# x loaded twice, once by columns, with denser fillers around the routing and the last tile added by parts, in a routed expert kernel

**Trace summary.** One profiled execution on the slowest core, in us unless ns is written; L12 is line 12 of the kernel. 1 busy time (PEld: TensorE's weight loads), 2 busy tenths in 40 slices (PEclk: granted clock), 3 DMA queues, 4 the chain that ended last, 5 costly groups with the idle time before them and its releaser, 6 DMA issues.

```text
span 106.7 us, 2546 instructions
## 1 busy us (share of the span) xinstructions
PE 93.4 (88%) x839; PEld 88.7 (83%) x839; DVE 58.2 (55%) x175; ACT 43.1 (40%) x123; POOL 59.8 (56%) x74
## 2 busy tenths in 40 slices
PE   0448999788899879999899999999999999999950
PEld 0428897548799769999799999999999999999950
DVE  5677989979694213378943355522333333343771
ACT  3168834079774104333123335555433333334300
POOL 7647940481151777777777732777677775331110
PEclk9999999975599999999999999999999999999999
DMA  2891999915305364899997759877877663006405
GB/s 61 223 377 45 289 412 395 416 71 131 93 14 183 63 223 123 186 326 383 287 329 278 224 109 215 299 246 240 266 233 249 215 221 129 22 17 226 174 0 197
DMA packets 7941, 21.84 MB, mean 205 GB/s; under 512 B 1542, under 2 KB 2442, under 8 KB 7801
## 3 DMA queue, kind: packets, MB, share of 16 engines
q1 hardware_dynamic: 6009, 18.72, 50.2%
q0 software_dynamic: 1344, 2.50, 10.8%
q10 hardware_dynamic: 576, 0.46, 1.6%
HBM read 18.53 MB, written 3.41 MB: 206 GB/s over the span
## 4 chain that ended last, share of the span: by engine, by line
PE 71%; DVE 16%; issue 5%; DMA 3%; ACT 1%; POOLq 1%; POOL 0%; DVEq 0%
PE ps_g L985 20%; PE ps_u L994 18%; PE ps_out L1010 17%; PE ps_x L968 5%; DMA tok<-tok_d,get_at 3%; PE ps_out L972 2%; DVE x_h L617 2%; DVE stats L562 2%; PE ps_x L849 1%; DVE x L624 1%; PE ps_u L863 1%; DVE x_sb L835 1%; PE ps_out L891 1%; DVE mix L580 1%; PE ps_g L882 1%
## 5 line engine op out<-in xcount | busy, mean ns | idle before, releaser
L416 POOL DMA_INDIRECT tok<-tok_d,get_at x21 | 21.9, 1045 | 9.8 <-issue 6.1
L425 POOL DMA_INDIRECT y_d<-y_sb,put_at x20 | 20.1, 1006 | 11.9 <-issue 5.2
L985 PE MATMUL ps_g<-tok_t,w_ring 128*128 128x128 f32 x184 | 25.1, 280 | 1.2 <-DVE tok_t L668 1.2
L1010 PE MATMUL ps_out<-wd_all,hid_t 128*128 (+1 forms) x184 | 24.4, 276 | 0.5 <-ACT y_sb L515 0.5
L985 PEld LDWEIGHTS ps_g<-tok_t,w_ring 128*128 128x128 f32 x184 | 22.8, 195 | 2.0 <-DVE tok_t L668 1.8
L994 PE MATMUL ps_u<-tok_t,w_ring 128*128 128x128 f32 x184 | 24.3, 275 | 0.0
L668 DVE COPY tok_t<-ps_out 128x128 f32<-128x128 f32 x21 | 6.1, 291 | 33.3 <-PE ps_out L972 33.3
L1010 PEld LDWEIGHTS ps_out<-wd_all,hid_t 128*128 128x128 f32 x184 | 22.4, 192 | 0.6 <-DVE hid_t L745 0.6
L994 PEld LDWEIGHTS ps_u<-tok_t,w_ring 128*128 128x128 f32 x184 | 22.4, 192 | 0.0
L494 ACT ACTIVATE relu_g<-ps_g 128x512 f32<-128x512 f32 x23 | 13.7, 596 | 15.7 <-PE ps_g L985 15.7
L745 DVE TENSOR_TENSOR hid_t<-relu_g,ps_u 128x512 f32<-128x512 f32 x23 | 15.6, 678 | 2.9 <-PE ps_u L994 2.9
(11 more groups left out here) (153 smaller groups left out, 118.6 us busy)
## 6 DMA issues: line engine op xcount, KB each, us to landing
w_ring<-w_gate_up SPq DMA_DIRECT2D x23, 512.0 KB, 5.2
wd_all<-w_down SPq DMA_DIRECT2D x1, 2048.0 KB, 7.8
ctx_sb<-ctx_rows SPq DMA_DIRECT2D x2, 512.0 KB, 5.5
y_d<-zeros SPq DMA_DIRECT2D x4, 256.0 KB, 5.8
y_back<-y_d SPq DMA_DIRECT2D x2, 512.0 KB, 4.0
x_sb<-x_rows SPq DMA_DIRECT2D x2, 256.0 KB, 6.2
tok_d<-xr SPq DMA_DIRECT2D x2, 256.0 KB, 3.1
tok<-tok_d,get_at POOLq DMA_INDIRECT x21, 5.2
```

The lines of the kernel that those rows point to most:

```text
L416: nc.gpsimd.indirect_dma_start(out=tok[:, j, :], out_offset=None, in_=tok_d, in_offset=bass.IndirectOffsetOnAxis(ap=get_at[:, j:j + 1], ax ...
L425: nc.gpsimd.indirect_dma_start(out=y_d, out_offset=bass.IndirectOffsetOnAxis(ap=put_at[:, j:j + 1], axis=0), in_=y_sb[:, j, :], in_offset= ...
L985: last = nc.tensor.matmul(ps_g[j % 2][:, c * P:(c + 1) * P], w_ring[:, j % RING, c * P:(c + 1) * P], tok_t[:, j % 3, :], start=True, stop= ...
L1010: last = nc.tensor.matmul(ps_out[1][:, 0:D], hid_t[:, j % 2, c * P:(c + 1) * P], wd[:, c * D:(c + 1) * D], start=(c == 0), stop=(c == FC - 1))
```

**Old kernel.**

| what | value |
|---|---|
| median of 3 runs | 108.99 us (108.87 to 110.26) |
| the profiled execution's own time | 108.44 us |
| its span | 106.7 us |
| mean granted clock of TensorE | 0.968 |
| TensorE busy | 93.4 us (88%) |
| VectorE busy | 58.2 us (55%) |
| ScalarE busy | 43.1 us (40%) |
| GpSimd busy | 59.8 us (56%) |
| first projection result used, by VectorE (x_h) | at 13.73 us |
| first gather of tokens asked for | at 33.57 us |
| last expert matmul of the loop ends | at 100.0 us |

**Computes.**

```python
h  = rmsnorm(layernorm(x), g_res) @ W_in.T + b_in
hp = rmsnorm(ctx, g_init)[..., :128]              # 8 sequences x 120 patches
# scan over the patches: s[p] = exp(-dt) * s[p-1] + exp(-0.001) * hp[p]
depool = associative_scan(...)
plug = clip(cumsum(boundary_mask) - 1, 0, 119)    # patch seen by each token
x = x + depool[plug] + h

xt = layernorm(x).reshape(1024, 128)
scores = softmax(xt @ Wr.T)                       # 8 experts
k_scores, k_ids = top_k(scores, 2)
k_w = k_scores / (k_scores.sum(-1) + eps)
h = relu(xt @ Wg[e].T) * (xt @ Wu[e].T)           # 512 wide, for each expert
out = sum over the two chosen e of k_w * (h @ Wd[e].T)
x = x + out
```

**Patch.** x is stored a second time by columns on the host and loaded into the tile that the turned x had; the eight turns on TensorE and the two copies on ScalarE go. VectorE adds projection and depooled part half by half. The router's weights are repeated eight times, so that the logits' matmuls have 64 columns instead of 8, of which the first 8 are read. The fillers are 2, 5, 3 and 3 instead of 2, 3, 2 and 1. The weights' split on VectorE is spread over three tiles, what follows it comes two tiles later, and 11 tiles instead of 9 are scaled afterwards. The last tile's matmuls go part by part instead of sequence by sequence.

```diff
--- before.py
+++ after.py
@@ -35,7 +35,7 @@
 DIRECT = 2
 
 LATE = 3
-PLAIN = 9
+PLAIN = 11
 PARTS = 3
 MORE = T // P - 1
 RING = 4
@@ -43,7 +43,9 @@
 RMS_EPS = 1e-5
 F32_EPS = float(np.finfo(np.float32).eps)
 LOW = -3.0e38
-WARM = (2, 3, 2, 1)
+WARM = (2, 5, 3, 3)
+
+WIDE = 8
 
 
 A_WIN, A_GINIT, A_ROUTER, A_GRES, A_ALL = 0, 128, 256, 264, 265
@@ -51,7 +53,7 @@
 C_DESC, C_STEP, C_TILE, C_COL, C_CODE, C_BASE, C_SKIP, C_ROW, C_ALL = 0, 8, 15, 38, 166, 182, 190, 198, 199
 
 
-def build(nc, x_rows, ctx_rows, mask_t, params, decays, consts, bias, w_gate_up, w_down, out):
+def build(nc, x_rows, x_cols, ctx_rows, mask_t, params, decays, consts, bias, w_gate_up, w_down, out):
     with ExitStack() as stack:
         def sb(name, shape, dt=F32):
             return stack.enter_context(nc.sbuf_tensor(name, shape, dt))
@@ -95,7 +97,7 @@
         seq_cols = sb("seq_cols", [PL, B, B], BF16)
         w_in_g = sb("w_in_g", [P, D])
         w_in_c = sb("w_in_c", [P, D])
-        w_rt_c = sb("w_rt_c", [P, E])
+        w_rt_c = sb("w_rt_c", [P, WIDE * E])
         half_neg = sb("half_neg", [P, 8])
         mask_i = sb("mask_i", [PL, B], I32)
         mask_f = sb("mask_f", [PL, B])
@@ -227,8 +229,7 @@
         mix_ready = sem("mix_ready")
         var_ready = sem("var_ready")
         rstd_ready = sem("rstd_ready")
-        xt_ps = sem("xt_ps")
-        xt_ready = sem("xt_ready")
+        xt_in = [sem(f"xt_in{h}") for h in range(HALVES)]
         proj_ps = sem("proj_ps")
         xh_ready = sem("xh_ready")
         depool_ps = sem("depool_ps")
@@ -293,6 +294,8 @@
             for h in range(HALVES):
                 sp.dma_start(ctx_sb[:, seqs(h), :], cv[:, seqs(h), :]).then_inc(ctx_half[h], 16)
             for h in range(HALVES):
+                sp.dma_start(x_t[:, cols(h)], x_cols[:, cols(h)]).then_inc(xt_in[h], 16)
+            for h in range(HALVES):
                 sp.dma_start(x_sb[:, seqs(h), :], xv[:, seqs(h), :]).then_inc(x_in[h], 16)
             sp.dma_start(con[:], consts).then_inc(con_in, 16)
             sp.dma_start(patch[PL:PL + 1, :, :].rearrange("a b d -> a (b d)"), bias).then_inc(bias_in, 16)
@@ -451,16 +454,13 @@
             act.wait_ge(winc_ps, 1)
             nc.scalar.activation(w_in_c[:], ps_out[1][:, 0:D], ACT.Copy).then_inc(winc_ready, 1)
             act.wait_ge(rtc_ps, 1)
-            nc.scalar.activation(w_rt_c[:], ps_out[0][:, 0:E], ACT.Copy).then_inc(rtc_ready, 1)
-            def copy_xt(h):
-                act.wait_ge(xt_ps, h + 1)
-                nc.scalar.activation(x_t[:, cols(h)], ps_x[h][:], ACT.Copy).then_inc(xt_ready, 1)
-
+            nc.scalar.activation(w_rt_c[:].rearrange("p (r e) -> p r e", r=WIDE),
+                                 ps_out[0][:, 0:E].rearrange("p (r e) -> p r e", r=1).to_broadcast([P, WIDE, E]),
+                                 ACT.Copy).then_inc(rtc_ready, 1)
             act.wait_ge(decay_in, 16)
             nc.scalar.activation(decay_hi[:], decay[0:PL, 0:PL], ACT.Copy).then_inc(decay_ready, 1)
             squares(0)
             squares(1)
-            copy_xt(0)
 
             def scale_mix(h):
 
@@ -473,7 +473,6 @@
                 last.then_inc(mix_ready, 1)
 
             scale_mix(0)
-            copy_xt(1)
             scale_mix(1)
             for h in range(HALVES):
                 act.wait_ge(x1t_ps, h + 1)
@@ -626,10 +625,9 @@
                                         ).then_inc(x1_ready, 1)
                 dve.wait_ge(x1_ready, h + 1)
 
-            add_projection(0)
-            add_projection(1)
-            add_depooled(0)
-            add_depooled(1)
+            for h in range(HALVES):
+                add_projection(h)
+                add_depooled(h)
             at0 = row_stats(x1, 1, 0)
             at1 = row_stats(x1, 1, 1)
             moments(1, 0, at0)
@@ -641,7 +639,7 @@
                 return v.rearrange("p (b a) -> p b a", a=1).to_broadcast([P, B, E])
 
 
-            logits = ps_x[1][:, 0:B * E].rearrange("p (b e) -> p b e", b=B)
+            logits = ps_x[1][:].rearrange("p (b r e) -> p b r e", b=B, r=WIDE)[:, :, 0, :]
             dve.wait_ge(logits_ps, 1)
             chain(nc.vector.reduce_max(top[:, 0, :], logits, AX_X))
             nc.vector.tensor_tensor(lgm[:], logits, wide(top[:, 0, :]), ALU.subtract).then_inc(lgm_ready, 1)
@@ -756,7 +754,7 @@
                 chain(nc.vector.reciprocal(weight[:, 0, :], den[:]))
                 nc.vector.tensor_tensor(weight[:, 1, :], ex2[:], weight[:, 0, :], ALU.mult).then_inc(weight_ready, 1)
 
-            def split_weights():
+            def split_top():
 
 
                 dve.wait_ge(in_tile_ready, 1)
@@ -765,8 +763,14 @@
                     choice_weight[:], in_tile[:],
                     weight[:].rearrange("p k (b a) -> p (k b) a", a=1).to_broadcast([P, KB, NT]), ALU.mult))
                 chain(nc.vector.tensor_copy(weight_part[:, :, 0, :], choice_weight[:]))
+
+            def split_mid():
+
                 chain(nc.vector.tensor_tensor(rest1[:], choice_weight[:], weight_part[:, :, 0, :], ALU.subtract))
                 chain(nc.vector.tensor_copy(weight_part[:, :, 1, :], rest1[:]))
+
+            def split_low():
+
                 chain(nc.vector.tensor_tensor(rest2[:], rest1[:], weight_part[:, :, 1, :], ALU.subtract))
                 nc.vector.tensor_copy(weight_part[:, :, 2, :], rest2[:]).then_inc(part_ready, 1)
 
@@ -811,13 +815,17 @@
                 if j == 3:
                     weigh_choices()
                 if j == 4:
-                    split_weights()
+                    split_top()
                 if j == 5:
+                    split_mid()
+                if j == 6:
+                    split_low()
+                if j == 7:
                     late_slots()
-                if j == 7:
+                if j == 9:
                     sum_parts()
-                if 8 <= j < 8 + LATE:
-                    match_tokens(j - 8)
+                if 10 <= j < 10 + LATE:
+                    match_tokens(j - 10)
                 if NT - LATE <= j < NT - 1:
                     take_top(j - (NT - LATE))
 
@@ -864,10 +872,6 @@
                                         start=(b == 0), stop=(b == B - 1))
             last.then_inc(count_ready, 1)
 
-            def turn_x(h):
-                pe.wait_ge(x_in[h], 16)
-                transpose_half(x_sb, ps_x[h], h, xt_ps)
-
             def mix_decays(h):
                 pe.wait_ge(decay_ready, 2)
                 pe.wait_ge(pick_ready, h + 1)
@@ -876,7 +880,7 @@
                                  ).then_inc(mix_ps, 1)
 
             def project(h):
-                pe.wait_ge(xt_ready, h + 1)
+                pe.wait_ge(xt_in[h], 16)
                 for j in range(HB):
                     b = h * HB + j
                     last = nc.tensor.matmul(ps_g[h][:, j * D:(j + 1) * D], x_t[:, b * S:(b + 1) * S], w_in_c[:],
@@ -891,10 +895,8 @@
                     last = nc.tensor.matmul(ps_out[h][0:PL, j * S:(j + 1) * S], seq_rows[:, h * HB + j, :], plug_b[:],
                                             start=True, stop=True)
                 last.then_inc(plug_bc, 1)
-            turn_x(0)
             mix_decays(0)
             mix_decays(1)
-            turn_x(1)
             project(0)
             project(1)
             pe.wait_ge(bias_in, 16)
@@ -918,7 +920,8 @@
             for h in range(HALVES):
                 pe.wait_ge(x1t_ready, h + 1)
                 for j in range(h * HB, (h + 1) * HB):
-                    last = nc.tensor.matmul(ps_x[1][:, j * E:(j + 1) * E], x1_t[:, j * S:(j + 1) * S], w_rt_c[:],
+                    last = nc.tensor.matmul(ps_x[1][:, j * WIDE * E:(j + 1) * WIDE * E],
+                                            x1_t[:, j * S:(j + 1) * S], w_rt_c[:],
                                             start=True, stop=True)
             last.then_inc(logits_ps, 1)
             keep_clock(WARM[1])
@@ -1031,17 +1034,35 @@
                 pe.wait_ge(low_ready, at + 1)
                 for b in range(B):
                     for c in range(PARTS):
-                        last = nc.tensor.matmul(ps_x[b // HB][:, (b % HB) * D:(b % HB + 1) * D],
-                                                slot_token[:, at, b * S:(b + 1) * S], y_part[:, at, c, :],
-                                                start=(at == 0 and b % HB == 0 and c == 0),
-                                                stop=(at == LATE - 1 and c == PARTS - 1), skip_group_check=True)
-                    if at == LATE - 1 and b % HB == HB - 1:
+                        add_part(at, b, c)
+
+            def add_part(at, b, c):
+
+                return nc.tensor.matmul(ps_x[b // HB][:, (b % HB) * D:(b % HB + 1) * D],
+                                        slot_token[:, at, b * S:(b + 1) * S], y_part[:, at, c, :],
+                                        start=(at == 0 and b % HB == 0 and c == 0),
+                                        stop=(at == LATE - 1 and c == PARTS - 1), skip_group_check=True)
+
```

(19 more changed lines are left out.)

**Forecast.** It took TensorE alone to bound the expert loop, so savings ahead reach the end. Front 0.25, clock 1.55, loop 0.6 and end 0.3 sum to 2.7 us, thus 106.3 us, range 105.3 to 108.4.

**Outcome.** New time over old: 1.0225, so slower.

The changed kernel takes 111.87 us (median of 5 runs) against 109.12 us before: a ratio of 1.0225, 95% interval 1.0153 to 1.0296. It is slower than the kernel before; whether by more than 2% the interval leaves open. The ratio leaves out the changed kernel's slowest execution, 113.28 us, which the median of five contains. The profiled execution took 111.56 us, with a span of 109.8 us; TensorE's mean granted clock rose from 0.968 to 0.989 all the same.

What follows compares the result with a forecast made beforehand.

Steps and rivals of the forecast that it cites:

- What is saved ahead of the loop reaches the end: Whole kernel: waits run through TensorE and VectorE, the expert loop is bound by TensorE alone, so front savings reach the end.
- Turns gone, 0.25 us won: Front: x's eight turns leave TensorE; GpSimd's first power and VectorE's adds limit the gain to 0.25 us.
- Clock kept through the routing, 1.55 us: Routing, half speed before from about 22.6 to 28.7 us: full clock saves 1.55 us; 6 in 10 to hold.
- the copy of the picks: Routing on VectorE: reached when the slots are done, at 27.23 instead of 28.15 us, a gain of 0.9 us.
- the first gate matmuls: Routing, TensorE: 0.89 instead of 1.54 us if the clock holds, a gain of 0.65 us.
- Wider logits cost nothing: Router logits on TensorE: their 16 passes take as long as 128-column ones, so no added time.
- Weights split over three tiles, 0.6 us: Expert loop: the one wait, for VectorE's splitting of the weights, with gate matmuls drawn out to 1.16, goes; 0.6 us.
- Last tile by parts, 0.3 us: End: the last tile's matmuls wait for the lowest part; by parts the first half is complete about 0.3 us earlier.
- The strongest way to a slower time: Front: clock falls earlier, stretching transposes, logits and fillers by some 3 us, to about 111 us; slower by over 2% 0.04.

**Why the prediction was wrong.**

The prediction was 106.3 us, faster by 2.7; measured were 111.87 us, slower by 2.25% (1.53 to 2.96%). The main cause is a step that it never took: it put the 20 scatters of tile results on GpSimd at nothing. The kernel copies the results of its first tiles before their weights are known, multiplies them by the weights later, and only then can GpSimd scatter them to DRAM. The change does so for 11 instead of 9 tiles, and begins with the multiplying at the twelfth tile instead of the tenth; the first scatter waits for the first of these. It went from 65.94 to 71.36 us. From there they follow back to back, mostly every 1.29 us; 25.5 us pass from the first to the last, which was issued at 96.83 instead of 93.42, the read-back asked for at 99.10 instead of 95.66 us, and VectorE's last sums wait for that. With 10 tiles instead of 11, all else of the change kept, the kernel took 109.19 us, the time of the kernel before (ratio 1.0006, 0.9978 to 1.0034). The kernel before with 11 tiles and nothing else took 113.58 us (ratio 1.0386). Both directions show the same cause. With it taken away the rest of the change together gained nothing, where 2.7 us were forecast.

Point by point, as the prediction had it:

- "What is saved ahead of the loop reaches the end, since TensorE alone binds it." Wrong twice. At the back, GpSimd's scatters became the binding chain. At the front, the second gather of tokens is a limit of its own: with the turns put back unread, the gathers' places were ready 1.2 us earlier, the gather took 5.10 us, and the fourth tile began at 39.83 instead of 39.90 us. With a competing 512 KB transfer held back as well it still took 4.29 us and landed at 39.07. In all four runs with an early x1 it landed 1.12 to 1.15 us after the end of a 16 KB packet of the instruction queue; where that packet fell elsewhere the second gather took 3.6 us.
- Turns gone, 0.25 us won. Wrong sign: x1 was complete 1.64 us later, at 18.86 instead of 17.22 us. The step took the projection at its old duration and removed the work in front of it. TensorE then stood for 0.51 us ahead of the matmuls with the decays, and the 16 projection instructions ran at half the rate, 3.41 us. With the turns put back they took 1.79, with two plain fillers in the gap 2.20 us. This loss did not reach the end either: the kernel with 10 tiles had it and was level with the kernel before. Nor did the new order of the adds help: with the turns back VectorE still ended x1 only at 17.69, since on the chain the second half's adds (1.14 us) come after the first half's sum, and that waits for TensorE's depooled part until 15.02 us.
- Clock kept through the routing, 1.55 us. It was kept, and the total came out near: from the end of x1 to the end of get_at it was 16.33 us before (17.22 to 33.55) and 14.80 after (18.86 to 33.66), 1.53 us less. The terms did not come out so well: the copy of the picks came 1.06 us earlier behind x1, where 0.9 were forecast, and the first gate matmuls took 1.16 us and not 0.89, a gain of 0.38 instead of 0.65. In the kernel before they take 1.16 us behind a wait even at the full clock, at 38.64 and 52.36 us; and the clock there was back only after 29 us, not at 28.7. Wider logits cost nothing, as forecast (their 16 passes took 1.95 us before and 1.96 after); whether they or the fillers kept the clock was not tried apart. The gain was used up by the slow projection: get_at, the places for the gathers, came at the same time as before.
- Weights split over three tiles, 0.6 us. The wait is gone from 52 us. But ahead of the ninth tile's down projection, behind the matmuls that sum the slots' weights, a pause of 0.15 us and matmuls drawn out to 1.15 instead of 0.89 us appeared, 0.41 us together. About 0.2 us were left. What makes the pause was not tried.
- Last tile by parts, 0.3 us. Not seen, because the end is that of the read-back. With 10 tiles scaled afterwards TensorE had done the top parts by 102 us and then stood 0.50 us for the middle part, started the rest at 102.43 and the kernel still ended by the read-back, which landed at 102.47.
- The strongest way to a slower time that it named, a fall of the clock at the front and 111 us, hit the number by another road. That agreement is luck: the slow rate at the front did occur, in the projection and not in the routing, but the kernel with 10 tiles had it as well (3.42 us of projection) and was as fast as the kernel before.

How the rows should have been read. Before the change the first scatter started at 65.94 us and 25.5 us of scatters would have ended the series with an issue at 91.4; the last one was issued at 93.42, because it waited for its tile. So GpSimd had 2.0 us of slack, which shows as idle time of 1.03 and 1.81 us in front of its last two scatters. Two tiles of 2.79 us are a delay of 5.6; over the slack that is 3.6 us, and 3.4 were measured.

The front's rate is not in the record of the clock. This is the stretch from 12 to 13 us of the changed kernel (busy time and instructions of TensorE, its weight loads, VectorE, ScalarE, GpSimd; granted clock, share of the DMA engines, GB/s):

```profile
12.00:13.00 1.00, 1.00 (x6) 1.00 (x6) 0.93 (x8) 1.00 (x5) 0.99 (x2) 1.00 0.99 410
```

The kernel before has 9 TensorE instructions in that microsecond against 6, and the same clock of 1.00. Only durations tell: the decays' 512-column matmuls take 0.43 us, the projection's instructions 0.21 us at the slow rate and 0.11 at the full one. The Trainium skill, page "TensorE: Matmul & The Clock Gate", Part 1, says that the array's clock is by default at half rate, 1.2 GHz, and that activity releases it, and gives 427 ns for 512 columns at that rate; the 0.43 us of this trace agree. The same part warns that the recorded clock events are not to be trusted one by one on trn2; the stretch above, with a recorded clock of 1.00 and instructions of twice their later time, agrees.

**What to carry to other kernels.**

A change that delays the first of a series of transfers has to be priced on the engine that issues the series: count times spacing from the new start, against the slack that its last members show as waits for results. Work that looks superfluous on TensorE may be what brings it to its full rate; when it is removed, price what follows at the slow rate, unless something fills the gap. And before a gain in the front is carried to the end, look for a second limit right behind the first, here a gather of 5 us that ended, in every run where it was long, just behind a packet of instructions.

**What the runs showed of the hardware.**

- A scatter or gather of 128 rows of 512 bytes by GpSimd takes mostly 0.98 to 1.0 us of it and recurs every 1.29 to 1.30 us. The Trainium skill, page "DMA: Bandwidth & Descriptors", section "SWDGE vs HWDGE vs iDMA", says that for such transfers a core of GpSimd computes the descriptors in software; the steady 1.29 us of these traces agree with a cost on the issuing engine.
- After the last scatter was issued, some 2.25 us passed until SyncE went on to the read-back, in the kernel before (93.42 to 95.66) as in the changed one (96.83 to 99.10).
- In the changed kernel the granted clock read 1.00 from 7 to 15 us although the 16 projection instructions took 0.21 us each there, and 0.11 with the turns put back. In both kernels without TensorE work in the gap before the decays the 16 took 3.41 and 3.42 us, in the three with turns there 1.79, with two fillers 2.20.
- A second gather, issued 1.3 us behind the first, took 4.29 us even with little on the DMA engines but the gathers themselves, where the first took 2.72; 15 of its 16 data packets had ended 2.1 us before it landed. It landed 1.12 us after the end of a 16 KB packet of the instruction queue that took 1.40 us; in three other runs the distance was 1.14 to 1.15 us.
- With TensorE standing 3.59 us before its last matmuls, the granted clock fell to 0.50 and 24 matmuls took 2.72 us instead of 1.50; with waits of 2.10 us at the same place it stayed at 1.00.
